# Scan matmuls among the positional products and ahead of the wait for the turned output, in the head attention of a macaron block

**Trace summary.** The page is one execution under the profiler, slowest core; times in us unless marked ns, Lnnn a source line. Parts: engine busy times, 40 slices in busy tenths (PEclk is TensorE's granted clock), DMA queues, the critical chain, the costliest instruction groups (busy, mean ns, idle before and its releaser), DMA issues. The chain is left out here.

```text
span 3268.8 us, 55607 instructions
## 1 busy us (share of the span) xinstructions
PE 2945.8 (90%) x20650; PEld 1756.6 (54%) x20650; DVE 2127.5 (65%) x3315; ACT 1782.9 (55%) x3477; POOL 792.0 (24%) x1400
## 2 busy tenths in 40 slices
PE   5787999996979999999999999999876588799999
PEld 2566888883433333333333333333343267588888
DVE  3444555443568999999999999999234344455554
ACT  3344443331206888888888888888733244434333
POOL 4543210000131222222222222211102454320000
PEclk8898999997968999999999999999987799799999
DMA  7795111104574544444455544442043488411100
GB/s 220 236 280 174 46 36 30 33 23 163 195 137 55 60 57 55 56 54 56 60 60 60 60 59 60 53 53 31 8 153 109 114 272 286 123 49 35 33 30 20
DMA packets 447084, 301.88 MB, mean 92 GB/s; under 512 B 170323, under 2 KB 421560, under 8 KB 446824
## 3 DMA queue, kind: packets, MB, share of 16 engines
q1 hardware_dynamic: 412904, 214.46, 32.9%
q0 software_dynamic: 33920, 83.93, 8.2%
HBM read 183.14 MB, written 118.78 MB: 92 GB/s over the span
## 5 line engine op out<-in xcount | busy, mean ns | idle before, releaser
L1463 DVE TENSOR_REDUCE mx_ha<-s_ps_ha 128x2 f32<-128x1024 f32 x1024 | 1243.0, 1221 | 103.9 <-PE s_ps_ha L1370 98.2
L1528 ACT ACTIVATE probs_ha<-s_ps_ha 128x512 f32<-128x512 f32 x2048 | 1109.0, 595 | 217.5 <-PE s_ps_ha L1381 84.1
L1370 PE MATMUL s_ps_ha<-ks_ha,qs_ha 48*128 48x512 f32 x2048 | 761.5, 455 | 18.0 <-DMA ks_ha<-parts_d 13.2
L1381 PE MATMUL s_ps_ha<-qs_ha,ks_ha 50*128 50x512 f32 x2048 | 750.5, 446 | 0.7 <-ACT probs_ha L1528 0.2
L1392 PE MATMUL o_ps_ha<-probs_ha,vs_ha 128*32 128x256 f32 (+1 forms) x7936 | 649.2, 399 | 21.4 <-DVE oT_ha L1490 21.4
L1370 PEld LDWEIGHTS s_ps_ha<-ks_ha,qs_ha 48*128 48x128 f32 x2048 | 314.3, 190 | 452.9 <-DVE mx_ha L1463 360.8
L885 ACT ACTIVATE probsT_a<-pT_ps_a 128x512 fp32r<-128x512 f32 x256 | 146.4, 597 | 424.6 <-PE pT_ps_a L758 424.6
L1392 PEld LDWEIGHTS o_ps_ha<-probs_ha,vs_ha 128*32 128x32 f32 x7936 | 156.7, 108 | 381.4 <-issue 179.1
L1381 PEld LDWEIGHTS s_ps_ha<-qs_ha,ks_ha 50*128 50x128 f32 x2048 | 306.2, 186 | 32.7 <-ACT probs_ha L1528 32.2
L1321 POOL TENSOR_TENSOR onorm_ha<-oT_ha,rinv_ha 128x256 f32<-128x256 f32 x32 | 19.9, 622 | 1006.4 <-DVE rinv_ha L1493 1006.4
L802 DVE TENSOR_REDUCE nmax_a<-s_ps_a 128x1 f32<-128x2048 f32 x64 | 146.7, 2292 | 168.0 <-PE s_ps_a L747 168.0
(11 more groups left out here) (198 smaller groups left out, 3931.7 us busy)
## 6 DMA issues: line engine op xcount, KB each, us to landing
xs_p<-xs_d SPq DMA_DIRECT2D x282, 128.0 KB
ys_d<-y_p SPq DMA_DIRECT2D x66, 512.0 KB, 3.6
qs_ha<-parts_d SPq DMA_DIRECT2D x192, 128.0 KB, 6.1
ks_ha<-parts_d SPq DMA_DIRECT2D x192, 128.0 KB, 6.8
parts_d<-parts_hp POOLq DMA_DIRECT2D x32, 512.0 KB, 3.1
leaf_w_p<-in_wa SPq DMA_DIRECT2D x6, 1048.0 KB
leaf_w_p<-in_wb SPq DMA_DIRECT2D x6, 1040.0 KB
xs_d<-y_p SPq DMA_DIRECT2D x6, 1024.0 KB, 10.7
```

Source lines behind the costliest of these rows:

```text
L1370: nc.tensor.matmul(s1_ps[:, e % BANKS, :], qs[0:QKROWS, n % SLOTS, c, :], ks[0:QKROWS, n % SLOTS, g * 4:(g + 1) * 4, :].rearrange("p c t - ...
L1381: nc.tensor.matmul(out, ks[LOW:LOW + KR, n % SLOTS, c, :], qs[LOW:LOW + KR, n % SLOTS, g * 4:(g + 1) * 4, :].rearrange("p c t -> p (c t)") ...
L1463: nc.vector.reduce_max(mx[:, at:at + 2], s1_ps[:, e % BANKS:e % BANKS + 2, :], AX_X).then_inc(s1_free, 1)
L1528: nc.scalar.activation(probs[:, (n + c) % (LATE + 1), g * 512:(g + 1) * 512], s2_ps[:, turn % TURNS, :], ACT.Exp).then_inc(s2_free, 1)
```

**Starting point.**

| what | before |
|---|---|
| median of 3 runs | 3269.2 us (3265.41 to 3275.4) |
| profiled execution, its own time | 3270.52 us |
| its span in the profile | 3268.8 us |
| TensorE, VectorE, ScalarE busy, whole span | 2945.8, 2127.5, 1782.9 us |
| the same within 1100 to 2200 us, head attention only | 1081.14, 1024.58, 905.27 us |
| granted TensorE clock within 1100 to 2200 us | 1.00 |
| scan (L1370), score (L1381), exponential (L1528), maximum (L1463), mean of one | 455, 446, 595, 1221 ns |

**Task.**

```python
qm = q.reshape(d_batch * NB_HEADS, q_len, d_head)
km = k.reshape(d_batch * NB_HEADS, q_len, d_head)
vm = v.reshape(d_batch * NB_HEADS, q_len, d_head)
att = jnp.einsum('nqd,nkd->nqk', qm, km)
att = jax.nn.softmax(att, axis=-1)
single = rel_bias[buckets]                                # by relative position
batch_pos = jnp.transpose(jnp.tile(single, (1, 1, d_batch)), (2, 0, 1))
att_out = jnp.einsum('nqk,nkd->nqd', att + batch_pos, vm)
```

**Modification.** Scans can now be issued ahead of their place through `feed`, which remembers what has been issued. Two scans of chunk 9's place go behind the second positional product and two behind the fifth; the scans for groups 2 and 3 of chunk 2's place go in front of the wait for the turned output. In their old places those scans are left out, so the number of scans and their order stay.

```diff
-            def positions(h, half):
+            def positions(h, half, feed=None):
...
                 add(band[:, k, 1, :], values, 0, start=True)
                 add(band[:, k, 2, :], values, 1)
+                if feed:
+                    feed(0)
                 add(band[:, k, 0, :], values, -1)
                 add(far[:, k, 0, :], sums_below, 2)
                 add(far[:, k, 1, :], sums_above, -2, stop=True).then_inc(s2_made, 1)
+                if feed:
+                    feed(2)
 
             def step(n):
...
+                fed = set()
+
+                def feed(c, k):
+                    ahead = n + 1 if c < RC - LEAD else n + 2
+                    if ahead >= BLOCKS or (c, k) in fed:
+                        return
+                    if c == RC - LEAD and k == 0:
+                        pe.wait_ge(scan_loaded[ahead % SLOTS], 16 * LOADS * (ahead // SLOTS + 1))
+                    scan(ahead, (c + LEAD) % RC * QG + k)
+                    fed.add((c, k))
+
+                def feed_pair(c, k):
+                    feed(c, k)
+                    feed(c, k + 1)
+
                 for c in range(RC):
-                    ahead = n + 1 if c < RC - LEAD else n + 2
-                    if c == RC - LEAD and ahead < BLOCKS:
-                        pe.wait_ge(scan_loaded[ahead % SLOTS], 16 * LOADS * (ahead // SLOTS + 1))
                     for k in range(QG):
-                        if ahead < BLOCKS:
-                            scan(ahead, (c + LEAD) % RC * QG + k)
+                        feed(c, k)
                         score(n, c, k)
                         if k % 2 == 0:
                             continue
                         if c >= LATE:
                             if c == LATE and k == 1 and n > 0:
+                                feed_pair(c, 2)
                                 pe.wait_ge(turn_step, 2 * n - 1)
                             products(n, c - LATE, k // 2)
                         elif n > 0:
                             products(n - 1, RC + c - LATE, k // 2)
                     if c == POS_AT and n // 2 + 1 < HEADS:
-                        positions(n // 2 + 1, n % 2)
+                        positions(n // 2 + 1, n % 2, lambda k: feed_pair(POS_AT + 1, k))
```

**After the run.** The kernel now needs 0.76% more time.

| what | before | after |
|---|---|---|
| median of 10 runs | 3276.12 us (3265.41 to 3282.31) | 3298.12 us (3290.42 to 3313.53) |
| ratio, 95% interval | | 1.0076 (1.0057 to 1.0096) |
| profiled execution, its own time; its span | 3270.52; 3268.8 us | 3296.12; 3294.4 us |
| PE, DVE, ACT busy within 1100 to 2200 us | 1081, 1025, 905 us | 1092, 1002, 883 us |
| one block of the head attention, mean of 13 (12 after) | 42.55 us | 43.46 us |

The kernel is slower by 0.76%, 24.8 us with an interval of 18.6 to 31.4 us (ratio less one, times 3269 us); the two medians themselves lie 22.0 us apart. A block is measured from one turn of the output (VectorE's transpose) to the next. Here are two turns of the kernel before (L1490) and two of the changed kernel (L1506), in the timeline of VectorE.

What follows compares the result with a forecast made beforehand. The prediction took TensorE to bound the head attention. From 3269.2 us, +19.5 us at the positional products and -3 us at the turned output gave about 3286 us, range 3264 to 3304 us.

Steps and rivals of the forecast that it cites:

- TensorE sets the pace and VectorE's gap is not on the path: Head attention: TensorE bounds it; filling VectorE's gap of 2.8 us a block brings nothing by itself.
- The rival that up to 80 us would come back: Head attention: VectorE's pace sets TensorE's through four scan banks; half of 80 us gives about 3230 us; any faster outcome 0.16.
- the smaller one: Positional products: scans slip in beside the products' weight loads for nearly nothing; no size given; any faster outcome 0.16.
- a scan away from the scores costs TensorE its own time: Positional products: a scan sent alone costs about 0.24 us, read from the spacing 1517.62 to 1517.86.
- the term of the positional products: Positional products: +0.96 us for scans, -0.3 us for scores, net +0.65 us in 30 blocks, +19.5 us.
- Four scans were counted alone: Positional products: four scans of each block run alone at about 0.24 us each, +0.96 us.
- The scores left behind: Old place of the scans: four scores then run alone, 0.5 us for two instead of 0.66, -0.3 us a block.
- The five products: Positional products: the five products with scans sent among them stay 2.20 us long.
- the scans in front of the turned output: Wait of 0.71 us at the turned output: two scans move in, -0.1 us in 31 blocks, -3 us.
- The predicted +16.5 us: Whole kernel: +19.5 us at the positional products and -3 us at the turned output, on 3269.2 us; slower had chance 0.62.

**Why the direction was right and the size too small.**

The change made the kernel 0.76% slower (ratio 1.0076, interval 1.0057 to 1.0096; 24.8 us). The main cause is the two scans that it puts between the second and third positional product: with these alone a block of the head attention took 43.41 us instead of 42.55 us, and with the whole change 43.46 us. Thirty blocks at 0.86 us are 26 us. Their cost is their own streams, about 0.2 us each, and two changes of matmul shape on TensorE, about 0.2 us each.

**That TensorE sets the pace and VectorE's gap is not on the path** was right. The change broke VectorE's idle stretch of 2.20 us at the positional products into three, none over 1.24 us, and the block grew. VectorE's waits for scans rose from 71.7 to 92.8 us in 1100 us. The rival that up to 80 us would come back had nothing in it. Nor had the smaller one, that scans slip in beside the products' weight loads for nearly nothing: a single scan between two products put 0.43 us between their starts.

**That a scan away from the scores costs TensorE its own time** was right in kind: it does where no score is near. A scan uses partitions 0 to 47 and a score 64 to 113, and they run side by side: two of each take 0.66 us, and two scores without scans take 0.66 us as well. With all four scans put behind the last positional product, two of them stood alone and the block grew by 0.48 us, 0.24 us a scan, the figure that the prediction had read from the spacing of two starts. The Trainium skill, "TensorE: Matmul & The Clock Gate", part 3, "Packing small matmuls", says that matmuls on different row groups run concurrently; the trace agrees, with starts 0.01 us apart.

**What was mis-sized is the term of the positional products: +0.96 us for four scans, less 0.3 us for the scores that they leave, net +0.65 us a block; it measured +0.86 us.** Three of its parts were off, and that the sum came so near is partly luck: 0.54 us too much for the scans stood against 0.3 us that is not given back and 0.44 us that was left out.
- Four scans were counted alone. Only two are: the two behind the last product run beside the next two scores. With only two scans put there the block stayed at 42.56 us.
- The scores left behind were to give back 0.3 us. They give nothing: their pair takes 0.66 us with or without scans beside it. A scan beside a score is free, so taking it away saves nothing.
- The five products were to "stay 2.20 us long". They do not: each time TensorE goes over to a matmul of another shape about 0.2 us is lost. One scan between the products cost 0.65 us a block and two cost 0.86 us, so a scan streams in 0.21 us and the way there and back costs 0.44 us. With all four scans behind the products, where two stood alone as well but without a way there and back, the block was 0.38 us shorter than with two between them. A kernel that only split the positional products around four products with the values, the same work with one change of shape more, had a block of 42.80 us, 0.25 us longer, of which the timeline shows 0.19 us at the products behind the change. The Trainium skill, "TensorEngine Tiling (Array Packing)", "Key Properties", says that changing the tiling mode drains TensorE; these 0.2 us agree with it, though no run here tells a drain from a weight load that could not be hidden.

So the sum that fits is two scans at 0.21 us and two changes of shape at 0.22 us: 0.86 us. The split is good to a few hundredths: by the starts in the timelines it is 0.23 and 0.20 us.

**That the scans in front of the turned output would bring almost nothing** was right, -0.1 us predicted and 0.00 measured: with these alone the kernel took 3271.28 us against 3270.08 us (ratio 1.0002, 0.998 to 1.0024), the block 42.55 us. TensorE's wait of 0.7 us is gone from the list, but the wide products still start when VectorE has turned the output, the first scores come behind them, ScalarE starts with these, and the fourth score waits for ScalarE (0.22 us). From the turn to the next products it is 3.40 us in both kernels.

The predicted +16.5 us thus missed 30 times 0.2 us from the products, and counted 3 us of gain at the turned output that did not come. The time, 3298 us, lies in the stated range, 12 us above the 3286 us forecast; 7 us of these are the base, since the kernel before has a median of 3276.12 us in ten runs and had 3269.2 us in the three that the forecast started from.

**What to carry to other kernels.**

Before moving a matmul into another engine's gap, look at what it runs beside now: one that shares the array with a partner on other partitions is free where it is, and here it cost its full stream, 0.21 to 0.24 us, wherever no partner was near. Count the changes of matmul shape in TensorE's order of work too; here each cost as much as a 512-column scan, and two scans among products of another shape cost twice their stream. A wait that disappears from the list of waits is no gain until the distance between two fixed points behind it has shrunk: measure one period of the loop, from one mark to the next.

**What the hardware showed that was not expected.**

- Two scans issued ahead of two scores still pair with them. In program order they are scan, scan, score, score; by their starts, scan and score (1539.79 and 1539.80 us), then scan and score (1540.12 and 1540.14 us), and the block stays at 42.56 us.
- One change of matmul shape costs about 0.2 us: 0.25 us for one more between positional products and products with the values, 0.44 us for two between positional products and scans.
- The block repeats to 0.04 us within a trace, while the time of the whole kernel scatters over 17 us in ten runs before and 23 us after. So a difference of 0.2 us a block is plain where one run of the total tells little; one of 0.04 us is not.
- Where a profiled run is longer than its blocks explain, the rest lies outside the head attention (15.0 us ahead of the first turn in the kernel with four scans behind the positional products), and long runs have a lower mean granted TensorE clock. Within 1100 to 2200 us the clock was 1.00 in the profiles of both kernels; its mean over the whole run was 0.941 in the fastest run of the changed kernel (3290 us) and 0.933 in the slowest (3314 us).
